# The last turn of y moved ahead of one tile pair's products, and row statistics taken in pairs, in a graph heat-step and layer-norm kernel on eight cores

## The chip, the cores and the metric

The kernel runs on all 8 cores of one Trainium2 chip. The cores do not exchange data: each computes 512 of the 4096 rows of the result. The metric is the device time in microseconds (us) of the slowest core. A core's engines are TensorE (PE, with its weight loads shown as PEld), VectorE (DVE), ScalarE (ACT), GpSimd (POOL) and SyncE (SP), which only issues transfers here.

## The reference

`evecs` is the 4096x4096 matrix `adj` and C is 128. What is computed is

```python
t_eff = jnp.clip(t[0], 1e-08, None)
x_spec = jnp.einsum('nk,nc->kc', evecs, x)
coefs = jnp.exp(-evals * t_eff)[:, None]
out = jnp.einsum('nk,kc->nc', evecs, coefs * x_spec)
x = _layernorm(x + out, axis=-1)        # (x - mean) / sqrt(var + 1e-5), per row of 128
```

## The kernel before

**Work of a core.** Every core reads the whole of `adj` (64 MB) and needs all of `x_spec`, but only its own 512 rows of the second product. The columns of `adj` go in nine blocks, of 256, seven times 512, and 256 columns. For each block the first product sums y (128 channels x the block's columns) over all 4096 rows in `y_ps`. Float32 inputs are split in a high and a low part, each product is three matmuls (high by high, low by high, high by low), and the splits are made on ScalarE (`a_hi`) and VectorE (`a_lo`) chunk by chunk as the data arrive.

**After a block.** ScalarE copies y from PSUM into `y_sb` (`copy_y`, L307), TensorE turns it by transposes into `yt_ps` (`turn_y`, L479), VectorE multiplies by the coefficients into `s_sb` (`scale_y`, L383), ScalarE rounds it into `s_hi` (`spectrum_high`, L314), and VectorE makes the rest `s_lo` (`spectrum_low`, L390). Then `second_product` (L486, L487, L490) adds the block's columns into `o_ps` (128 channels x 512 own rows), one column tile kt of 128 at a time: two matmuls with `s_hi`, and one with `s_lo`. Given a list of tiles, it does all the `s_hi` matmuls first and the `s_lo` ones after them.

**What sets the order.** Every engine's program is written out by hand, and engines meet at semaphores; an engine's program is in order, so a wait holds all that stands behind it on that engine. `plan()` says beside which chunk of the first product each step of the previous block stands. Column tiles 26 to 29 belong to the last block but one (`LAST - 1`, 512 columns), tiles 30 and 31 to the last (`LAST`, 256 columns). `plan()` puts the products of tiles 26 and 27 beside the last two chunks; a step that stands beside a chunk comes behind that chunk's own matmuls, so those of tile 27 come behind the last matmul of the first product. The products of tiles 28 and 29 are left over for the end of TensorE's program, where `turn_y(LAST)` stands behind them, and the products of tiles 30 and 31 behind that.

**The end.** ScalarE copies `o_ps` to SBUF in two halves (L341, `o_sb` is `s_sb`), TensorE turns it in four transposes into rows (L516), and the layer norm follows: VectorE takes statistics of four row tiles u (L412) and aggregates them into mean and variance (L415), ScalarE takes the root (L344), VectorE the reciprocal (L418) and the shift -mean/std (L420). ScalarE then writes row tiles 0 and 1 as scale times row plus bias (L347), and VectorE tiles 2 and 3 as multiply then add (L424). Each half goes out in a transfer of its own: that of ScalarE's rows is issued by ScalarE (L350), that of VectorE's rows by SyncE (L269), which then waits for both.

Of the kernel before, what the change touches and what calls it, by code (L numbers as in the profile page):

```python
# [21 lines left out]
ALU = mybir.AluOpType  # L22
ACT = mybir.ActivationFunctionType

CORES = 8
P = 128
# [3 lines left out]
OT = OWN // P  # L30
# [6 lines left out]
LAST = BLOCKS - 1  # L37
# [14 lines left out]
FIRST_KT = [s // P for s in STARTS] + [KT]  # L52
# [41 lines left out]
def plan():  # L94
# [6 lines left out]
    for b in range(BLOCKS):  # L101
# [14 lines left out]
        for j in range(tiles):  # L116
            if b < LAST - 1 or j < 2:
                add("second", after + second + j, FIRST_KT[b] + j)
# [3 lines left out]
def heat_layernorm(nc, x, adj, evals, t, out):  # L122
    beside = plan()

    with ExitStack() as ctx:
        def sb(name, shape, dt=F32):
            return ctx.enter_context(nc.sbuf_tensor(name, shape, dt))
# [4 lines left out]
        def sem(name):  # L132
            return ctx.enter_context(nc.semaphore(name))
# [17 lines left out]
        coef = sb("coef", [P, KT])  # L151
        eps_sb = sb("eps_sb", [P, 1])

        o_sb = s_sb
        out_sb = y_sb[:].rearrange("p (u c) -> p u c", u=OT)
        stats = sb("stats", [P, OT, 6])
        mean_var = sb("mean_var", [P, OT, 2])
        std = sb("std", [P, OT])
        rstd = sb("rstd", [P, OT])
        shift = sb("shift", [P, OT])  # L160

# [15 lines left out]
        ident_r_ready = sem("ident_r_ready")  # L177
        eps_ready = sem("eps_ready")
        t_ready = sem("t_ready")
        coef_ready = sem("coef_ready")  # L180
        root_tried = sem("root_tried")
        x_hi_ready = sem("x_hi_ready")
        x_lo_ready = sem("x_lo_ready")
# [13 lines left out]
        o_transposed = sem("o_transposed")  # L197
        stats_ready = sem("stats_ready")
        mean_var_ready = sem("mean_var_ready")
        std_ready = sem("std_ready")  # L200
        rstd_ready = sem("rstd_ready")
# [16 lines left out]
        def half(a, k):  # L218
            size = a.shape[-1] // 2
            return a[:, k * size:(k + 1) * size]  # L220

        def loaded(load, start):
# [13 lines left out]
        def own_rows(u):  # L236
            return turn_ps[:, u, :C]
# [44 lines left out]
        def _(act):  # L282
# [59 lines left out]
            act.wait_ge(root_tried, 1)  # L342
            act.wait_ge(mean_var_ready, 1)
            act.activation(std[:], mean_var[:, :, 1], ACT.Sqrt, bias=eps_sb[:]).then_inc(std_ready, 1)  # L344
            act.wait_ge(shift_ready, 1)
# [7 lines left out]
        def _(dve):  # L353
# [55 lines left out]
            spectrum_low(LAST)  # L409
            for u in range(OT):  # L410
                dve.wait_ge(o_transposed, u + 1)
                dve.bn_stats(stats[:, u], own_rows(u)).then_inc(stats_ready, 1)  # L412
            dve.wait_ge(stats_ready, OT)
            for u in range(OT):
                last = dve.bn_aggr(mean_var[:, u], stats[:, u])  # L415
            last.then_inc(mean_var_ready, 1)
            dve.wait_ge(std_ready, 1)
            dve.reciprocal(rstd[:], std[:]).then_inc(rstd_ready, 1)  # L418
            dve.wait_ge(rstd_ready, 1)
            dve.scalar_tensor_tensor(shift[:], mean_var[:, :, 0], -1.0, rstd[:], ALU.mult, ALU.mult  # L420
                                     ).then_inc(shift_ready, 1)
            dve.wait_ge(shift_ready, 1)
            for u in range(OT // 2, OT):
                dve.tensor_scalar(out_sb[:, u], own_rows(u), rstd[:, u:u + 1], shift[:, u:u + 1],  # L424
                                  ALU.mult, ALU.add).then_inc(rows_ready_dve, 1)

        @block.tensor
        def _(pe):
# [80 lines left out]


            second_product([FIRST_KT[LAST] - 2, FIRST_KT[LAST] - 1])
            turn_y(LAST)
            second_product(range(FIRST_KT[LAST], KT))
# [39 lines left out]
```

## Time and profile before

| | us |
|---|---|
| median of three runs (lowest, highest) | 259.15 (258.14, 259.23) |
| the profiled execution's own time | 258.29 |
| span of its slowest core, core 2 | 256.7 |
| spans of the eight cores | 250.4 to 256.7 |
| TensorE busy on core 2 | 233.7 (91%) |
| VectorE busy | 192.3 (75%) |
| ScalarE busy | 168.5 (66%) |

The span runs from a core's first to its last instruction; the profiled time has 1.6 us around it. Busy time is an average over the whole span, and the end of the program looks different from its middle: the last 30 us have almost no transfers any more, and in the last 10 us the engines take turns.

### The profile page before, as it was taken

The page shows a single profiled execution, that of the slowest core. Times are in us where ns is not written, and L with a number is a line of the kernel's source. Part 1 is how long each engine was busy: PE and PEld are TensorE (multiplying, and loading weights), DVE is VectorE, ACT ScalarE, POOL GpSimd, SP SyncE. Part 2 cuts the span into 40 slices and gives each one's busy share as a digit, 9 for nine tenths or more (in the row PEclk, how much of TensorE's full clock was granted, in tenths as well). Part 3 has the DMA queues.
Part 4 walks back from the last instruction along what each step waited for, and adds up shares of the span by engine and source line. Part 5 has one row for each costly group of instructions (what it writes and reads, how often), then busy time and mean ns, then how long its engine had stood idle before and what let it go on. Part 6 is the DMA issues. An engine that isn't in the chain of part 4 may idle for free.

```text
span 256.7 us, 4013 instructions; the slowest of 8 cores (250.4 to 256.7 us)
## 1 busy us (share of the span) xinstructions
PE 233.7 (91%) x1152; PEld 190.9 (74%) x1152; DVE 192.3 (75%) x215; ACT 168.5 (66%) x210; POOL 1.9 (1%) x8
## 2 busy tenths in 40 slices
PE   4599967799959999999999999999999999999971
PEld 2487744568748888888888888888888888889950
DVE  1377856477998898988799779986898699965313
ACT  2379666466876787777777667866787578755112
POOL 2000000000000000000000000000000000000000
PEclk9799999999979999999999999999999999999998
DMA  6999999999999999999999999998999899600001
GB/s 86 281 272 239 293 267 342 325 341 347 338 347 340 345 340 343 345 338 324 346 311 350 306 315 296 342 347 267 313 317 351 286 281 315 223 0 4 0 0 45
DMA packets 14053, 69.75 MB, mean 272 GB/s; under 512 B 1600, under 2 KB 1872, under 8 KB 6992
## 3 DMA queue, kind: packets, MB, share of 16 engines
q1 hardware_dynamic: 13824, 69.34, 83.2%
q8 instruction: 11, 0.18, 0.4%
q0 software_dynamic: 64, 0.02, 0.2%
q10 hardware_dynamic: 144, 0.13, 0.2%
q14 instruction: 10, 0.08, 0.1%
HBM read 69.22 MB, written 0.26 MB: 271 GB/s over the span
## 4 chain that ended last, share of the span: by engine, by line
PE 70%; DMA 16%; SPq 8%; issue 2%; ACT 1%; DVE 1%; ACTq 0%; DVEq 0%
PE y_ps L444 19%; PE y_ps L448 19%; PE y_ps L445 18%; DMA raw<-adj 16%; SPq L245 5%; PE turn_ps L469 4%; SPq L250 3%; PE o_ps L486 3%; PE o_ps L490 3%; PE o_ps L487 3%; PE yt_ps L479 2%; ACT a_hi L293 1%; DVE a_lo L366 0%; ACT y_sb L347 0%; DVE stats L412 0%
## 5 line engine op out<-in xcount | busy, mean ns | idle before, releaser
L366 DVE TENSOR_TENSOR a_lo<-raw,a_hi 128x1024 fp32r<-128x1024 f32 (+1 forms) x142 | 156.2, 1118 | 45.0 <-ACT a_hi L293 41.9
L293 ACT ACTIVATE a_hi<-raw 128x1024 fp32r<-128x1024 f32 (+1 forms) x142 | 136.1, 973 | 65.0 <-PE y_ps L448 38.1
L444 PE MATMUL y_ps<-a_hi,x_hi 128*128 128x512 f32 (+1 forms) x288 | 108.3, 382 | 9.9 <-ACT a_hi L293 9.5
L445 PE MATMUL y_ps<-a_hi,x_lo 128*128 128x512 f32 (+1 forms) x288 | 105.0, 370 | 0.0
L448 PE MATMUL y_ps<-a_lo,x_hi 128*128 128x512 f32 (+1 forms) x288 | 84.1, 375 | 0.8 <-DVE a_lo L366 0.5
L444 PEld LDWEIGHTS y_ps<-a_hi,x_hi 128*128 128x128 f32 x288 | 55.2, 192 | 22.6 <-issue 14.0
L448 PEld LDWEIGHTS y_ps<-a_lo,x_hi 128*128 128x128 f32 x288 | 51.8, 191 | 13.9 <-issue 4.7
L445 PEld LDWEIGHTS y_ps<-a_hi,x_lo 128*128 128x128 f32 x288 | 55.4, 192 | 8.5
L371 DVE TENSOR_TENSOR at_lo<-turn_ps,at_hi 128x512 fp32r<-128x512 f32 x32 | 21.9, 684 | 0.0
L300 ACT ACTIVATE at_hi<-turn_ps 128x512 fp32r<-128x512 f32 x32 | 18.6, 580 | 1.3 <-PE turn_ps L469 1.3
L469 PE MATMUL turn_ps<-ident,raw 128*128 128x128 f32 x128 | 19.2, 272 | 0.0
L469 PEld LDWEIGHTS turn_ps<-ident,raw 128*128 128x128 f32 x128 | 15.9, 140 | 3.8
L486 PE MATMUL o_ps<-at_hi,s_hi 128*128 128x512 f32 x32 | 14.1, 442 | 1.5 <-ACT s_hi L314 1.5
L487 PE MATMUL o_ps<-at_lo,s_hi 128*128 128x512 f32 x32 | 12.5, 392 | 0.0
L490 PE MATMUL o_ps<-at_hi,s_lo 128*128 128x512 f32 x32 | 12.3, 394 | 0.0
L383 DVE TENSOR_TENSOR s_sb<-yt_ps,coef 128x512 f32<-128x512 f32 (+1 forms) x9 | 5.6, 626 | 7.3 <-PE yt_ps L479 7.3
L314 ACT ACTIVATE s_hi<-s_sb 128x512 fp32r<-128x512 f32 (+1 forms) x9 | 5.3, 584 | 6.2 <-DVE s_sb L383 6.2
L360 DVE TENSOR_TENSOR x_lo<-raw,x_hi 128x512 fp32r<-128x512 f32 x8 | 5.5, 688 | 4.1 <-ACT x_hi L285 4.1
L307 ACT ACTIVATE y_sb<-y_ps 128x512 f32<-128x512 f32 (+1 forms) x9 | 4.8, 532 | 4.9 <-PE y_ps L448 4.9
L479 PE MATMUL yt_ps<-ident,y_sb 128*128 128x128 f32 x32 | 5.2, 284 | 2.9 <-ACT y_sb L307 2.9
L486 PEld LDWEIGHTS o_ps<-at_hi,s_hi 128*128 128x128 f32 x32 | 6.1, 189 | 2.2 <-issue 1.7
L479 PEld LDWEIGHTS yt_ps<-ident,y_sb 128*128 128x128 f32 x32 | 4.0, 142 | 4.2 <-issue 3.3
(38 smaller groups left out, 51.1 us busy)
## 6 DMA issues: line engine op xcount, KB each, us to landing
raw<-adj SPq DMA_DIRECT2D x55, 1024.0 KB, 21.4
raw<-adj SPq DMA_DIRECT2D x28, 256.0 KB, 8.5
raw<-x SPq DMA_DIRECT2D x8, 256.0 KB, 7.7
raw<-adj SPq DMA_DIRECT2D x4, 512.0 KB, 13.0
out<-y_sb SPq DMA_DIRECT2D x1, 128.0 KB, 1.9
out<-y_sb ACTq DMA_DIRECT2D x1, 128.0 KB, 2.0
evals_sb<-evals POOLq DMA_DIRECT2D x1, 16.0 KB, 6.1
t_sb<-t POOLq DMA_DIRECT2D x1, 0.5 KB, 7.8
```

What stands on the lines that cost most here:

```text
L293: act.activation(split_chunk(a_hi, c), raw_chunk(c), ACT.Copy).then_inc(a_hi_ready, 1)
L300: act.activation(at_hi[:, kt % TURNED], turn_ps[:, kt % OT], ACT.Copy).then_inc(at_hi_ready, 1)
L366: dve.tensor_tensor(split_chunk(a_lo, c), raw_chunk(c), split_chunk(a_hi, c).bitcast(F32), ALU.subtract).then_inc(a_lo_ready, 1)
L371: dve.tensor_tensor(at_lo[:, kt % TURNED], turn_ps[:, kt % OT], at_hi[:, kt % TURNED].bitcast(F32), ALU.subtract).then_inc(at_lo_ready, 1)
L444: pe.matmul(y, x_hi[:, n], hi[:, columns], start=c == FIRST_CHUNK[b] and i == 0, stop=False)
L445: pe.matmul(y, x_lo[:, n], hi[:, columns], start=False, stop=False)
L448: last = pe.matmul(y, x_hi[:, n], lo[:, columns], start=False, stop=c == FIRST_CHUNK[b + 1] - 1 and i == len(tiles) - 1)
L469: last = pe.transpose(turn_ps[:, kt % OT, u * P:(u + 1) * P], raw[:, own_load(b) % RAW, start:start + P], ident[:])
L479: last = pe.transpose(yt_ps[:, j * C:(j + 1) * C], y_sb[:, j * P:(j + 1) * P], ident[:])
L486: pe.matmul(o_ps[:], spectrum(s_hi, kt), at_hi[:, kt % TURNED], start=False, stop=False)
L487: pe.matmul(o_ps[:], spectrum(s_hi, kt), at_lo[:, kt % TURNED], start=False, stop=False)
L490: pe.matmul(o_ps[:], spectrum(s_lo, kt), at_hi[:, kt % TURNED], start=False, stop=kt == KT - 1).then_inc(second_done, 1)
```

## The change

There are three edits. First, `turn_y(LAST)` moves ahead of the products of tiles 28 and 29. For this tile 27 leaves `plan()` and is written out at the end of TensorE's program, where the last chunk's matmuls still stand ahead of it. Second, VectorE takes the statistics of row tiles 0 and 1, aggregates them, and then does the same for tiles 2 and 3; ScalarE takes two roots of two values each, and VectorE two reciprocals. Third, VectorE's rows become subtract the mean, then multiply by 1/std, so that they need no shift: the shift is computed for ScalarE's two row tiles alone. The buffer `std` is also allocated earlier, and the semaphores `eps_ready` and `std_ready` get other numbers.

```diff
@@ plan
         for j in range(tiles):
-            if b < LAST - 1 or j < 2:
+            if b < LAST - 1 or j < 1:
                 add("second", after + second + j, FIRST_KT[b] + j)
...
+        def pair(a, k):
+            return a[:, k * OT // 2:(k + 1) * OT // 2]
@@ scalar
             act.wait_ge(root_tried, 1)
-            act.wait_ge(mean_var_ready, 1)
-            act.activation(std[:], mean_var[:, :, 1], ACT.Sqrt, bias=eps_sb[:]).then_inc(std_ready, 1)
+            for k in range(2):
+                act.wait_ge(mean_var_ready, k + 1)
+                act.activation(pair(std, k), pair(mean_var, k)[:, :, 1], ACT.Sqrt, bias=eps_sb[:]).then_inc(std_ready, 1)
             act.wait_ge(shift_ready, 1)
@@ vector
-            for u in range(OT):
-                dve.wait_ge(o_transposed, u + 1)
-                dve.bn_stats(stats[:, u], own_rows(u)).then_inc(stats_ready, 1)
-            dve.wait_ge(stats_ready, OT)
-            for u in range(OT):
-                last = dve.bn_aggr(mean_var[:, u], stats[:, u])
-            last.then_inc(mean_var_ready, 1)
-            dve.wait_ge(std_ready, 1)
-            dve.reciprocal(rstd[:], std[:]).then_inc(rstd_ready, 1)
-            dve.wait_ge(rstd_ready, 1)
-            dve.scalar_tensor_tensor(shift[:], mean_var[:, :, 0], -1.0, rstd[:], ALU.mult, ALU.mult
-                                     ).then_inc(shift_ready, 1)
-            dve.wait_ge(shift_ready, 1)
+            for k in range(2):
+                for u in range(k * OT // 2, (k + 1) * OT // 2):
+                    dve.wait_ge(o_transposed, u + 1)
+                    dve.bn_stats(stats[:, u], own_rows(u)).then_inc(stats_ready, 1)
+                dve.wait_ge(stats_ready, (k + 1) * OT // 2)
+                for u in range(k * OT // 2, (k + 1) * OT // 2):
+                    last = dve.bn_aggr(mean_var[:, u], stats[:, u])
+                last.then_inc(mean_var_ready, 1)
+            for k in range(2):
+                dve.wait_ge(std_ready, k + 1)
+                dve.reciprocal(pair(rstd, k), pair(std, k)).then_inc(rstd_ready, 1)
+                dve.wait_ge(rstd_ready, k + 1)
+                if k == 0:
+                    dve.scalar_tensor_tensor(shift[:], pair(mean_var, k)[:, :, 0], -1.0, pair(rstd, k), ALU.mult, ALU.mult
+                                             ).then_inc(shift_ready, 1)
             for u in range(OT // 2, OT):
-                dve.tensor_scalar(out_sb[:, u], own_rows(u), rstd[:, u:u + 1], shift[:, u:u + 1],
-                                  ALU.mult, ALU.add).then_inc(rows_ready_dve, 1)
+                dve.tensor_scalar(out_sb[:, u], own_rows(u), mean_var[:, u, 0:1], rstd[:, u:u + 1],
+                                  ALU.subtract, ALU.mult).then_inc(rows_ready_dve, 1)
@@ tensor
+            second_product([FIRST_KT[LAST] - 3])
+            turn_y(LAST)
             second_product([FIRST_KT[LAST] - 2, FIRST_KT[LAST] - 1])
-            turn_y(LAST)
             second_product(range(FIRST_KT[LAST], KT))
```

Near the end of TensorE's program before, from the last chunk's last matmuls (L448) on; L486, L487 and L490 are the three matmuls of a second product, and L479 is the turn of y:

```order
L448 MATMUL y_ps<-a_lo,x_hi 128x256 x2
L486 MATMUL o_ps<-at_hi,s_hi 128x512
L487 MATMUL o_ps<-at_lo,s_hi 128x512
L490 MATMUL o_ps<-at_hi,s_lo 128x512
L486 MATMUL o_ps<-at_hi,s_hi 128x512
L487 MATMUL o_ps<-at_lo,s_hi 128x512
L486 MATMUL o_ps<-at_hi,s_hi 128x512
L487 MATMUL o_ps<-at_lo,s_hi 128x512
L490 MATMUL o_ps<-at_hi,s_lo 128x512 x2
L479 MATMUL yt_ps<-ident,y_sb 128x128 x2
L486 MATMUL o_ps<-at_hi,s_hi 128x512
L487 MATMUL o_ps<-at_lo,s_hi 128x512
```

The same place of the changed program, whose lines are numbered a few higher (L454, L492, L493, L496, and L485 for the turn):

```order
L454 MATMUL y_ps<-a_lo,x_hi 128x256 x2
L492 MATMUL o_ps<-at_hi,s_hi 128x512
L493 MATMUL o_ps<-at_lo,s_hi 128x512
L496 MATMUL o_ps<-at_hi,s_lo 128x512
L485 MATMUL yt_ps<-ident,y_sb 128x128 x2
L492 MATMUL o_ps<-at_hi,s_hi 128x512
L493 MATMUL o_ps<-at_lo,s_hi 128x512
L492 MATMUL o_ps<-at_hi,s_hi 128x512
L493 MATMUL o_ps<-at_lo,s_hi 128x512
L496 MATMUL o_ps<-at_hi,s_lo 128x512 x2
L492 MATMUL o_ps<-at_hi,s_hi 128x512
L493 MATMUL o_ps<-at_lo,s_hi 128x512
```

The two transposes of y now stand behind tile 27's three matmuls, ahead of the six of tiles 28 and 29; nothing else changes place on TensorE.

The end of VectorE's program before, from the last scaling of y on:

```order
L383 TENSOR_TENSOR s_sb<-yt_ps,coef 128x256
L390 TENSOR_TENSOR s_lo<-s_sb,s_hi 128x256
L412 BN_STATS stats<-turn_ps 128x6 x4
L415 BN_AGGR mean_var<-stats 128x2 x4
L418 RECIPROCAL rstd<-std 128x4
L420 SCALAR_TENSOR_TENSOR shift<-mean_var,rstd 128x4
L424 TENSOR_SCALAR y_sb<-turn_ps,rstd,shift 128x128 x2
```

The same place of the changed program:

```order
L387 TENSOR_TENSOR s_sb<-yt_ps,coef 128x256
L394 TENSOR_TENSOR s_lo<-s_sb,s_hi 128x256
L417 BN_STATS stats<-turn_ps 128x6 x2
L420 BN_AGGR mean_var<-stats 128x2 x2
L417 BN_STATS stats<-turn_ps 128x6 x2
L420 BN_AGGR mean_var<-stats 128x2 x2
L424 RECIPROCAL rstd<-std 128x2
L427 SCALAR_TENSOR_TENSOR shift<-mean_var,rstd 128x2
L424 RECIPROCAL rstd<-std 128x2
L430 TENSOR_SCALAR y_sb<-turn_ps,mean_var,rstd 128x128 x2
```

The four statistics and four aggregations now alternate in pairs, there is a second reciprocal behind the shift, and the rows' TENSOR_SCALAR reads `mean_var` and `rstd` in place of `rstd` and `shift`.

## Rows read from the trace of the kernel before

**Rows 1.** The page: its first line, and the shares of the chain that ended last.

```profile
span 256.7 us, 4013 instructions; the slowest of 8 cores (250.4 to 256.7 us)
...
PE 70%; DMA 16%; SPq 8%; issue 2%; ACT 1%; DVE 1%; ACTq 0%; DVEq 0%
```

**Rows 2.** Timeline of core 2, 244.5 to 248.3 us: start, duration, engine, line, operation, [idle before <-releaser].

```profile
244.25 0.28 PE L448 MATMUL y_ps<-a_lo,x_hi 128*128 128x256 f32 x1
244.36 0.40 PE L486 MATMUL o_ps<-at_hi,s_hi 128*128 128x512 f32 x1
...
244.68 0.38 ACT L307 ACTIVATE y_sb<-y_ps 128x256 f32<-128x256 f32 x1 [4.87 <-PE y_ps L448]
244.83 0.39 PE L490 MATMUL o_ps<-at_hi,s_lo 128*128 128x512 f32 x1
...
245.06 0.40 PE L486 MATMUL o_ps<-at_hi,s_hi 128*128 128x512 f32 x1
...
245.98 0.62 PE L490 MATMUL o_ps<-at_hi,s_lo 128*128 128x512 f32 x2
246.21 0.37 PEld L479 LDWEIGHTS yt_ps<-ident,y_sb 128*128 128x128 f32 x2
246.44 0.38 PE L479 MATMUL yt_ps<-ident,y_sb 128*128 128x128 f32 x2
247.06 0.42 DVE L383 TENSOR_TENSOR s_sb<-yt_ps,coef 128x256 f32<-128x256 f32 x1 [6.46 <-PE yt_ps L479]
247.63 0.42 ACT L314 ACTIVATE s_hi<-s_sb 128x256 fp32r<-128x256 f32 x1 [2.57 <-DVE s_sb L383]
248.15 0.43 DVE L390 TENSOR_TENSOR s_lo<-s_sb,s_hi 128x256 fp32r<-128x256 f32 x1 [0.67 <-ACT s_hi L314]
248.27 0.19 PEld L486 LDWEIGHTS o_ps<-at_hi,s_hi 128*128 128x128 f32 x1 [1.69 <-issue]
248.30 0.47 PE L486 MATMUL o_ps<-at_hi,s_hi 128*128 128x512 f32 x1 [1.48 <-ACT s_hi L314]
```

**Rows 3.** Windows: length, busy time and count of PE, PEld, DVE, ACT, POOL; clock, DMA.

```profile
246.80:248.30 1.50, 0.02 (x2) 0.03 (x1) 0.57 (x2) 0.42 (x1) 0.00 (x0) 1.00 0.00 0
```

**Rows 4.** Timeline of core 2, 250 us to the last issues.

```profile
250.00 0.66 ACT L341 ACTIVATE s_sb<-o_ps 128x256 f32<-128x256 f32 x2 [1.95 <-PE o_ps L490]
250.50 0.54 PEld L516 LDWEIGHTS turn_ps<-ident,s_sb 128*128 128x128 f32 x4 [1.02 <-issue]
...
250.94 0.89 DVE L412 BATCH_NORM_STATS2 stats<-turn_ps 128x6 f32<-128x128 f32 x4 [2.36 <-PE turn_ps L516]
251.93 0.38 DVE L415 BATCH_NORM_AGGREGATE mean_var<-stats 128x2 f32<-128x6 f32 x4
252.40 0.30 ACT L344 ACTIVATE std<-mean_var,eps_sb 128x4 f32<-128x4 f32 x1 [1.75 <-DVE mean_var L415]
252.80 0.18 DVE L418 RECIPROCAL rstd<-std 128x4 f32<-128x4 f32 x1 [0.49 <-ACT std L344]
253.26 0.16 DVE L420 SCALAR_TENSOR_TENSOR shift<-mean_var,rstd 128x4 f32<-128x4 f32 x1 [0.28 <-DVE rstd L418]
253.52 0.81 ACT L347 ACTIVATE y_sb<-turn_ps,shift,rstd 128x128 f32<-128x128 f32 x2 [0.82 <-DVE shift L420]
253.54 0.73 DVE L424 TENSOR_SCALAR y_sb<-turn_ps,rstd,shift 128x128 f32<-128x128 f32 x2
254.34 0.34 SPq L269 DMA_DIRECT2D out<-y_sb  x1
254.41 0.38 ACTq L350 DMA_DIRECT2D out<-y_sb  x1
```

**Rows 5.** Timeline of VectorE alone, narrowed to the first two statistics.

```profile
250.94 0.49 DVE L412 BATCH_NORM_STATS2 stats<-turn_ps 128x6 f32<-128x128 f32 x2 [2.36 <-PE turn_ps L516]
```

**Rows 6.** The page: issues of the two output transfers, KB, us to landing.

```profile
out<-y_sb SPq DMA_DIRECT2D x1, 128.0 KB, 1.9
out<-y_sb ACTq DMA_DIRECT2D x1, 128.0 KB, 2.0
```

More of the change, by code:

```diff
@@ L152, in heat_layernorm @@
         eps_sb = sb("eps_sb", [P, 1])
+        std = sb("std", [P, OT])
         o_sb = s_sb
@@ L157, in heat_layernorm @@
         mean_var = sb("mean_var", [P, OT, 2])
-        std = sb("std", [P, OT])
         rstd = sb("rstd", [P, OT])
-        shift = sb("shift", [P, OT])
+        shift = sb("shift", [P, OT // 2])
         y_ps = ps("y_ps", [P, 2, WIDE])
@@ L177, in heat_layernorm @@
         ident_r_ready = sem("ident_r_ready")
-        eps_ready = sem("eps_ready")
         t_ready = sem("t_ready")
         coef_ready = sem("coef_ready")
+        eps_ready = sem("eps_ready")
         root_tried = sem("root_tried")
+        std_ready = sem("std_ready")
         x_hi_ready = sem("x_hi_ready")
@@ L199, in heat_layernorm @@
         mean_var_ready = sem("mean_var_ready")
-        std_ready = sem("std_ready")
         rstd_ready = sem("rstd_ready")
```

## The prediction

> **What bounds the kernel now.** I read the page's first line and its chain first: the span is 256.7 us, and 70% of the chain is TensorE, 16% input transfers [rows 1]. So the middle is a TensorE and data bound stretch that the change does not touch. What it touches is the end, where each engine waits for the one before it, so I read the timeline of core 2 from the last matmul of the first product on, and then the window between the turn of y and the last products.
>
> The reader is to see this in it. The first product's last matmul ends at 244.53 (244.25 + 0.28), ScalarE starts the copy of y at 244.68 and ends it at 245.06 [rows 2]. TensorE meanwhile works on tile 27 (from 244.36) and then, from 245.06 on, on tiles 28 and 29, and turns y only at 246.44, ended at 246.82 [rows 2]. So y lay ready for about 1.4 us. After the turn comes a relay: scaling on VectorE from 247.06, rounding on ScalarE from 247.63 to 248.05, and the first matmul of tile 30 at 248.30 [rows 2]. TensorE is busy 0.02 us of the 1.50 us in between, at a granted clock of 1.00, its 2.4 GHz level [rows 3]. Behind the last products comes a second relay, the layer norm, where again nearly nothing lies beside anything else [rows 4].
>
> **Part 1: the turn moves ahead of six matmuls.** In before, the six matmuls of tiles 28 and 29 take from 245.06 to 246.44, 1.38 us or 0.23 each [rows 2], all on the chain. In the changed kernel TensorE is free for the turn at the same 245.06, at which ScalarE's copy only ends. Now the turn waits for the copy. The hand-over from ScalarE to a weight load costs 0.12 us in one place (a copy that ends about 250.38, load at 250.50 [rows 4]) and 0.22 in the other (248.05 to 248.27 [rows 2]); a matmul starts 0.03 behind a load that it had to wait for (248.27, 248.30 [rows 2]). So the turn starts between 245.21 and 245.31, I take 245.26: 1.18 us earlier than 246.44. What follows it (scaling, rounding) finds VectorE and ScalarE idle, since their waits there are 6.46 and 2.57 us long [rows 2], so tile 30 comes 1.18 earlier too, at 247.12, if TensorE is free. Behind its two transposes (some 0.24 us of issue) it takes 1.38 us for tiles 28 and 29: 245.26 + 0.24 + 1.38 = 246.88. It is free 0.24 us before it is needed, so the six matmuls are wholly covered and a short idle stays. The cover is thin: did the products take 0.24 us more, each further 0.1 us would come off the gain. `s_lo` is ready as before, 0.28 us after tile 30's first matmul (248.15 + 0.43 against 248.30 [rows 2]), and needed only behind four matmuls of 0.23.
> The ends for this term: a gain of 1.13 (hand-over 0.22) and 1.42 (hand-over 0.12, relay as short, TensorE free at once; then tile 30 comes straight behind tile 29). I take 1.18. Leaving tile 27 out of the planner costs nothing: it stood behind the last chunk's matmuls already, and stands there now.
>
> **Part 2: statistics in pairs.** Statistics start every 0.20 us although each lasts 0.28 (two in 0.49 [rows 5], four in 0.89 [rows 4]), so they overlap. A wait on one's own result breaks this: the fourth ends at 251.83, the first aggregation starts at 251.93 [rows 4]. In before this break is paid once, in the changed kernel twice. Step by step from 250.94: statistics 0 and 1 end at 251.43; aggregations 0 and 1 start at 251.53 and about 251.62 (four in 0.38, so one each 0.07, and the first a little longer [rows 4]); statistics 2 starts about 251.70, or 251.80 if it must wait until the second aggregation ends; statistics 3 ends 0.49 after that, 252.19 (252.29); the last two aggregations start 0.10 later and end at 252.53 (252.63). Before, the last one ends at 252.31. So this costs 0.22, at most 0.32 us.
> The Trainium skill, "VectorE: DVE Perf Modes", section "The DRAIN you can't avoid", says that the semaphore between VectorE operations costs nothing extra, because the pipeline drains behind each one anyway. The trace does not agree for this operation: 0.20 us from start to start without a wait on the result, 0.38 (0.28 + 0.10) with one. By the rule the pair split would cost nothing, and the sum would be 0.22 us lower.
>
> **Part 3: no shift for VectorE's rows.** Call the end of the last aggregation A. Before: root at A + 0.09 for 0.30, reciprocal at A + 0.49 for 0.18, then 0.28 until the shift, which lasts 0.16; VectorE's rows start 0.12 behind that, at A + 1.23, and last 0.73; ScalarE's start at A + 1.21 and last 0.81 [rows 4]. After, the first pair's root is done before A. VectorE runs reciprocal 0 at once (about A - 0.05 to A + 0.13), shift 0 at A + 0.41 to A + 0.57 (the same 0.28 gap), reciprocal 1 from about A + 0.55 (the second root is visible at A + 0.49) to A + 0.73, and its rows 0.28 later at A + 1.01: 0.22 earlier relative to A, which part 2's 0.22 takes back. VectorE's rows end where they ended, about 254.27 less part 1. ScalarE's rows start at A + 0.67, 0.54 less relative to A, 0.32 less in all. The new subtract-and-multiply is not in the trace; I take the 0.73 us for two of the multiply-and-add, the same kind of instruction on the same tiles [rows 4]. Bounds: nothing below (same data), and ScalarE's 0.81 for two above. Roots and reciprocals of two values instead of four: at most the rows' 0.30 and 0.18, hardly less, as a shift of four values takes 0.16 [rows 4].
> **Which transfer ends last.** Before, SyncE issues at 254.34 and lands 1.9 us later, ScalarE at 254.41 and 2.0 later [rows 4, 6]: 256.24 and 256.41. After, ScalarE's is issued 0.32 earlier, SyncE's at the same place. So the end is now SyncE's, 0.17 earlier. Bounds for parts 2 and 3 with it: 0.4 gain (statistics 2 overlaps well and the landing gets shorter, as the two no longer share the engines) and 0.2 loss (0.10 from the statistics, 0.08 from slower rows, 0.19 from longer waits on VectorE). I take 0.17 gain.
>
> **Sum.** 1.18 + 0.17 = 1.35 us. On the profiled execution's own time, 258.29 (a span of 256.7 and 1.6 around it), that gives 256.94. It is the second lowest of the runs shown (258.14 to 259.23); against their median, 259.15, it gives **257.80**. Half a per cent is 1.30 us, about what a measurement of this kernel can tell from no change, so the forecast lies on that edge.
>
> **The rivals.**
> 1. *The pair split eats its gain.* The aggregations hold the statistics back, the reciprocals queue, and parts 2 and 3 together lose 0.2 us. Part 1 stays: 1.18 - 0.2 = 0.98 us, 258.2. For it: a wait on a reciprocal takes 0.28 us here, not 0.10, and there are two such waits now on VectorE's path [rows 4]. Against it: the first has the second root beside it. Chance 0.22.
> 2. *The pair split costs nothing* (the rule above): VectorE's rows come 0.22 earlier and ScalarE's 0.54, and the sum is 1.18 + 0.39 = 1.57 us, 257.6. The rows speak against it. Chance 0.10.
> 3. *TensorE takes tile 30 straight behind tile 29*: hand-overs at their shortest, 1.42 + 0.17 = 1.59 us, 257.55. Chance 0.08.
> 4. *The change hides.* The slowest core changes between executions, and input transfers, not the end, set which; the gain is there on every core, but the middle's variation covers it, and the time is 258.6 to 259.2. Against it: nothing of the end lies beside the middle. Chance 0.08.
> 5. *Slower: the turn blocks TensorE.* The turn now waits at TensorE's head with six matmuls behind it. If ScalarE's copy came late, all of TensorE would stand. The forecast has 0.2 us of such a wait. Each 0.1 us that the copy comes later than 245.06 costs 0.1: at 1.35 us late the kernel is as slow as before, and to be 1.3 us slower it must be 2.65 us late: 260.45. ScalarE was idle 4.87 us before the copy [rows 2] and nothing is queued ahead of it, so I give it 0.04.
> The forecast itself has 0.48.
>
> **How the numbers follow.** Runs of the same kernel are up to 1.09 us apart (258.14 to 259.23), so each case spreads by about 0.6 us around its time. For the forecast a bit over half lies beyond 1.30 us: 0.27 of 0.48. Rival 1 gives 0.06 of 0.22, rivals 2 and 3 0.15 of 0.18, rival 4 0.01: faster 0.50 with rounding. Slower is rival 5's 0.04 and a little of rival 4, 0.05; within 0.5% is the other 0.45. The range goes from the best bound with a good run (1.42 + 0.4 gain, and 0.3 for the runs: 257.0) to rival 1 with a run 0.5 worse (258.7).
>
> **What would show it.** Right: the turn's transposes at 0.1 to 0.3 us behind the end of the y copy; tile 30's first matmul 1.8 to 1.9 us behind that end where it was 3.24; TensorE's wait ahead of it 0.2 to 0.4 us instead of 1.48. From the first statistics to the last aggregation 1.59 us, before 1.37. Two reciprocals, the second followed by a gap of 0.28. ScalarE's transfer issued ahead of SyncE's by about 0.25 us. Wrong: a wait of TensorE ahead of the turn of over 0.5 us; a third gap in VectorE's norm; VectorE's rows ending over 9 us behind the start of the y copy (before 254.27 - 244.68 = 9.59, forecast 8.41).

## The result, and the profile after

| | before | after |
|---|---|---|
| median of twenty runs each (lowest, highest), us | 258.05 (255.76, 260.73) | 256.24 (254.55, 258.41) |
| ratio, 95% interval | | 0.9939 (0.9912 to 0.9967) |
| profiled execution, its own time, us | 258.29 | 256.73 |
| span of its slowest core, us | 256.7 | 255.2 |

The change makes the kernel 0.61% faster, 1.6 us of 258.05, with an interval from 0.9 to 2.3 us. Some executions fall in a slower state, in which the cores of one die show a lower clock; the ratio is that of the means of the others, and so not the quotient of the two medians, which is 0.9930. The absolute time lies below the predicted range of 257.0 to 258.7, and the kernel before is 1.1 us faster over twenty runs than the median of three from which the range was laid out.

The page of the changed kernel, its first line, its chain and its two output issues; the chain's shares are the same within a per cent as in [rows 1]:

```profile
span 255.2 us, 4018 instructions; the slowest of 8 cores (249.9 to 255.2 us)
...
PE 71%; DMA 17%; SPq 7%; issue 2%; DVE 1%; ACT 1%; DVEq 0%; ACTq 0%
...
out<-y_sb ACTq DMA_DIRECT2D x1, 128.0 KB, 2.0
out<-y_sb SPq DMA_DIRECT2D x1, 128.0 KB, 2.2
```

The timeline of its slowest core, core 5, from tile 27's products on (L310 copy of y, L485 its turn, L492, L493, L496 the second products, L387 scaling, L317 and L394 the split):

```profile
244.14 0.40 PE L493 MATMUL o_ps<-at_lo,s_hi 128*128 128x512 f32 x1
...
244.22 0.39 ACT L310 ACTIVATE y_sb<-y_ps 128x256 f32<-128x256 f32 x1 [4.87 <-PE y_ps L454]
244.37 0.39 PE L496 MATMUL o_ps<-at_hi,s_lo 128*128 128x512 f32 x1
244.82 0.20 PEld L485 LDWEIGHTS yt_ps<-ident,y_sb 128*128 128x128 f32 x2 [0.49 <-issue]
244.85 0.41 PE L485 MATMUL yt_ps<-ident,y_sb 128*128 128x128 f32 x2
...
245.09 0.48 PE L492 MATMUL o_ps<-at_hi,s_hi 128*128 128x512 f32 x1
...
245.51 0.42 DVE L387 TENSOR_TENSOR s_sb<-yt_ps,coef 128x256 f32<-128x256 f32 x1 [5.36 <-PE yt_ps L485]
...
246.08 0.42 ACT L317 ACTIVATE s_hi<-s_sb 128x256 fp32r<-128x256 f32 x1 [1.48 <-DVE s_sb L387]
246.11 0.62 PE L496 MATMUL o_ps<-at_hi,s_lo 128*128 128x512 f32 x2
246.60 0.42 DVE L394 TENSOR_TENSOR s_lo<-s_sb,s_hi 128x256 fp32r<-128x256 f32 x1 [0.67 <-ACT s_hi L317]
246.72 0.19 PEld L492 LDWEIGHTS o_ps<-at_hi,s_hi 128*128 128x128 f32 x1 [0.42 <-issue]
246.75 0.47 PE L492 MATMUL o_ps<-at_hi,s_hi 128*128 128x512 f32 x1
```

Against [rows 2] the reader is to see four things. The copy of y ends at 244.61 (244.22 + 0.39) and the turn starts at 244.85, right behind tile 27's products and a hand-over of 0.24 us. Six matmuls of tiles 28 and 29 (the first starts at 245.09, the last two at 246.11) now stand beside scaling and rounding. Tile 30's first matmul comes at 246.75, which is 2.53 us behind the start of the copy; before it was 248.30 - 244.68 = 3.62. And TensorE no longer stands still for 1.48 us there.

The end of the same core, from the first statistics on (L417 statistics, L420 aggregation, L348 root, L424 reciprocal, L427 shift, L351 and L430 the rows):

```profile
249.41 0.50 DVE L417 BATCH_NORM_STATS2 stats<-turn_ps 128x6 f32<-128x128 f32 x2 [2.38 <-PE turn_ps L523]
250.01 0.25 DVE L420 BATCH_NORM_AGGREGATE mean_var<-stats 128x2 f32<-128x6 f32 x2
250.17 0.46 DVE L417 BATCH_NORM_STATS2 stats<-turn_ps 128x6 f32<-128x128 f32 x2
250.35 0.29 ACT L348 ACTIVATE std<-mean_var,eps_sb 128x2 f32<-128x2 f32 x1 [1.22 <-DVE mean_var L420]
250.74 0.25 DVE L420 BATCH_NORM_AGGREGATE mean_var<-stats 128x2 f32<-128x6 f32 x2
251.08 0.30 ACT L348 ACTIVATE std<-mean_var,eps_sb 128x2 f32<-128x2 f32 x1 [0.43 <-DVE mean_var L420]
251.24 0.17 DVE L424 RECIPROCAL rstd<-std 128x2 f32<-128x2 f32 x1 [0.25 <-issue]
251.51 0.16 DVE L427 SCALAR_TENSOR_TENSOR shift<-mean_var,rstd 128x2 f32<-128x2 f32 x1
251.62 0.17 DVE L424 RECIPROCAL rstd<-std 128x2 f32<-128x2 f32 x1
251.77 0.81 ACT L351 ACTIVATE y_sb<-turn_ps,shift,rstd 128x128 f32<-128x128 f32 x2 [0.39 <-DVE shift L427]
251.89 0.73 DVE L430 TENSOR_SCALAR y_sb<-turn_ps,mean_var,rstd 128x128 f32<-128x128 f32 x2
252.65 0.40 ACTq L354 DMA_DIRECT2D out<-y_sb  x1
252.69 0.34 SPq L272 DMA_DIRECT2D out<-y_sb  x1
```

Against [rows 4] the last aggregation ends 1.58 us behind the first statistics instead of 1.37, and both engines' rows and both issues are earlier: ScalarE's issue at 3.24 instead of 3.47, SyncE's at 3.28 instead of 3.40. A wait of 0.25 us ahead of the first reciprocal is new, and the gap of 0.28 behind a reciprocal [rows 4] is 0.10 in both places.

These distances hardly differ between cores. From the copy of y to tile 30 the eight cores of an execution agree to 0.02 us; from the first statistics to the end most lie within 0.1 us of each other, and single cores up to 0.15 above. So their medians can be read to some 0.05 us, where whole runs scatter by some us. The table has the median over the eight cores of one profiled execution each, in us. The first and the last column count from the start of the last copy of y, the others from the start of the first statistics, to the start of the rows on ScalarE (ACT) and VectorE (DVE), to the issues of the two output transfers (by ScalarE, and by SyncE, SP) and to the end of the span. The rows from the fourth on belong to the experiments below.

| kernel | y copy to tile 30 | first statistics to rows ACT / DVE | to issue ACT / SP | to the end | y copy to the end |
|---|---|---|---|---|---|
| before | 3.62 | 2.59 / 2.60 | 3.47 / 3.40 | 5.81 | 12.08 |
| after | 2.53 | 2.36 / 2.48 | 3.25 / 3.28 | 5.76 | 10.95 |
| after, once more | 2.53 | 2.34 / 2.46 | 3.23 / 3.27 | 5.74 | 10.93 |
| turn alone | 2.53 | 2.59 / 2.60 | 3.47 / 3.40 | 5.81 | 11.00 |
| norm alone | 3.62 | 2.34 / 2.46 | 3.23 / 3.27 | 5.75 | 12.02 |
| turn first | 3.03 | 2.34 / 2.46 | 3.23 / 3.26 | 5.74 | 11.32 |
| turn later | 2.94 | 2.34 / 2.47 | 3.23 / 3.27 | 5.75 | 11.34 |
| after, 15 memsets | 2.53 | 2.00 / 2.34 | 2.88 / 3.14 | 5.32 | 10.51 |
| before, 15 memsets | 3.62 | 2.41 / 2.43 | 3.30 / 3.23 | 5.64 | 11.91 |
| turn, subtracting rows | 2.53 | 2.58 / 2.41 | 3.47 / 3.20 | 5.66 | 10.85 |
| one transfer | 2.53 | 2.34 / 2.46 | none / 3.28 | 5.60 | 10.79 |
| turn, pairs | 2.53 | 2.34 / 2.73 | 3.23 / 3.53 | 5.67 | 10.86 |
| memsets, three transfers | 2.53 | 1.99 / 2.34 | 2.88 / 2.82 | 5.31 | 10.50 |

So the end of the program is about 1.1 us shorter on every core, 1.13 in the median: 1.09 by the turn and 0.05 by the norm. A second profiled execution of the changed kernel gives the same to 0.02 us.

### The profile page after: what moved, and what is told of

Read it like the earlier page. It is cut to its first block, busy times and chain, and to the rows that moved or that the text cites. A ratio compares the mean times of both kernels' runs of the same rounds, so it can differ in the third digit from the quotient of the medians.

```text
span 255.2 us, 4018 instructions; the slowest of 8 cores (249.9 to 255.2 us)
## 1 busy us (share of the span) xinstructions
PE 235.1 (92%) x1152; PEld 192.3 (75%) x1152; DVE 192.4 (75%) x216; ACT 168.5 (66%) x211; POOL 1.9 (1%) x8
## 4 chain that ended last, share of the span: by engine, by line
PE 71%; DMA 17%; SPq 7%; issue 2%; DVE 1%; ACT 1%; DVEq 0%; ACTq 0%
PE y_ps L450 19%; PE y_ps L454 19%; PE y_ps L451 19%; DMA raw<-adj 17%; SPq L248 5%; PE turn_ps L475 4%; PE o_ps L492 3%; PE o_ps L496 3%; PE o_ps L493 3%; SPq L253 2%; PE yt_ps L485 2%; ACT a_hi L296 1%; DVE stats L417 0%; DVE a_lo L370 0%; ACT y_sb L310 0%
## 5 line engine op out<-in xcount | busy, mean ns | idle before, releaser
L454 PE MATMUL y_ps<-a_lo,x_hi 128*128 128x512 f32 (+1 forms) x288 | 84.4, 376 | 0.8 <-DVE a_lo L370 0.5
L454 PEld LDWEIGHTS y_ps<-a_lo,x_hi 128*128 128x128 f32 x288 | 52.4, 194 | 13.3 <-issue 4.0
L492 PE MATMUL o_ps<-at_hi,s_hi 128*128 128x512 f32 x32 | 14.3, 445 | 0.0
L493 PE MATMUL o_ps<-at_lo,s_hi 128*128 128x512 f32 x32 | 12.6, 393 | 0.0
L496 PE MATMUL o_ps<-at_hi,s_lo 128*128 128x512 f32 x32 | 12.3, 394 | 0.0
L387 DVE TENSOR_TENSOR s_sb<-yt_ps,coef 128x512 f32<-128x512 f32 (+1 forms) x9 | 5.6, 626 | 7.0 <-PE yt_ps L485 7.0
L317 ACT ACTIVATE s_hi<-s_sb 128x512 fp32r<-128x512 f32 (+1 forms) x9 | 5.3, 585 | 6.5 <-DVE s_sb L387 6.5
L485 PE MATMUL yt_ps<-ident,y_sb 128*128 128x128 f32 x32 | 5.7, 301 | 3.5 <-ACT y_sb L310 3.5
L485 PEld LDWEIGHTS yt_ps<-ident,y_sb 128*128 128x128 f32 x32 | 4.3, 154 | 5.3 <-issue 4.6
L310 ACT ACTIVATE y_sb<-y_ps 128x512 f32<-128x512 f32 (+1 forms) x9 | 4.8, 533 | 4.9 <-PE y_ps L454 4.9
L496 PEld LDWEIGHTS o_ps<-at_hi,s_lo 128*128 128x128 f32 x32 | 6.0, 188 | 1.4
```

Source lines behind the costliest of these rows:

```text
L454: last = pe.matmul(y, x_hi[:, n], lo[:, columns], start=False, stop=c == FIRST_CHUNK[b + 1] - 1 and i == len(tiles) - 1)
L485: last = pe.transpose(yt_ps[:, j * C:(j + 1) * C], y_sb[:, j * P:(j + 1) * P], ident[:])
L492: pe.matmul(o_ps[:], spectrum(s_hi, kt), at_hi[:, kt % TURNED], start=False, stop=False)
L493: pe.matmul(o_ps[:], spectrum(s_hi, kt), at_lo[:, kt % TURNED], start=False, stop=False)
L496: pe.matmul(o_ps[:], spectrum(s_lo, kt), at_hi[:, kt % TURNED], start=False, stop=kt == KT - 1).then_inc(second_done, 1)
```

## The experiments

Each ratio below is against runs of the kernel before that stood beside it. Where none is given there is one profiled execution, which is read by its distances alone.

**The turn alone, and the norm alone.** The first has of the diff only this, the second all but this:

```diff
-            if b < LAST - 1 or j < 2:
+            if b < LAST - 1 or j < 1:
...
+            second_product([FIRST_KT[LAST] - 3])
+            turn_y(LAST)
             second_product([FIRST_KT[LAST] - 2, FIRST_KT[LAST] - 1])
-            turn_y(LAST)
```

> The kernel before with the turn of the last y moved ahead of the products of tiles 28 and 29, and nothing of the norm changed. Theory A (the two traces: the gain is 1.13 us on every core, of which the move of the turn is 1.09): from the start of the last y copy to tile 30's first matmul 2.53 us (before 3.62), to the end of the span about 10.97 (before 12.08), first statistics to the end 5.81 as before; time 1.1 us or 0.42% lower. Theory B (a good part of the measured 1.6 us comes from the norm or from the moved buffer and semaphores): the time falls by under 0.3%, and another stretch of the trace differs from before.

> The changed kernel with the turn put back behind the products of tiles 28 and 29: pairs of statistics, the subtracting rows, the moved buffer and semaphores alone. Theory A: y copy to tile 30 3.62 us as before; first statistics to the end 5.76 (before 5.81), so 0.05 us lower, no difference in time. Theory B: 0.3 to 0.5 us (0.15 to 0.2%) or more lower, in the middle of the span or in the norm.

Measured: ratio 0.9932 (0.9906 to 0.9957) for the turn alone, 0.9998 (0.9967 to 1.003) for the norm alone. The distances are those of theory A to 0.04 us. For the norm, the buffer and the semaphores the traces show 0.06 us less at the end and nothing else, and the times show no gain; their interval, 0.33% to either side, does not exclude the 0.2% of theory B. And the turn alone gives 0.68% where its chain gives 1.08 us, 0.42%, just outside its interval. That is taken up below.

**The turn at other places.** In the changed kernel the turn is put first, or behind tile 28 as well:

```diff
-            second_product([FIRST_KT[LAST] - 3])
             turn_y(LAST)
+            second_product([FIRST_KT[LAST] - 3])
```
```diff
             second_product([FIRST_KT[LAST] - 3])
+            second_product([FIRST_KT[LAST] - 2])
             turn_y(LAST)
-            second_product([FIRST_KT[LAST] - 2, FIRST_KT[LAST] - 1])
+            second_product([FIRST_KT[LAST] - 1])
```

> The changed kernel with the turn ahead of tile 27's products too, right behind the first product. Theory A (the turn starts 0.24 us behind the end of the y copy wherever it stands earlier, and the products behind it then decide): TensorE idles about 0.8 us ahead of the turn, and all nine matmuls of 0.235 us stand behind it, so that they and not the relay are last: y copy to tile 30 about 0.63 + 0.24 + 2.15 = 3.0 us (changed kernel 2.53), the wait ahead of tile 30 is gone. Rival (the relay is still last, the products fit beside it): 2.53 as in the changed kernel.

> The changed kernel with the turn behind tile 27's and tile 28's products, ahead of tile 29's alone. Theory A (each matmul ahead of the turn counts in full once the copy is done; three of 0.23 us less 0.25 for the hand-over that they cover): the turn starts at about y copy + 1.07 us, tile 30 at y copy + 2.95, TensorE idle about 1.2 us ahead of it; 0.4 us slower than the changed kernel. Rival (only the number of matmuls beside the relay counts, three are enough): 2.53.

Turned first, on core 7: the copy of y, the weight load of the turn, and tile 30's first matmul:

```profile
244.91 0.38 ACT L310 ACTIVATE y_sb<-y_ps 128x256 f32<-128x256 f32 x1 [4.87 <-PE y_ps L454]
245.51 0.20 PEld L485 LDWEIGHTS yt_ps<-ident,y_sb 128*128 128x128 f32 x2 [0.96 <-issue]
...
247.93 0.39 PE L492 MATMUL o_ps<-at_hi,s_hi 128*128 128x512 f32 x1
```

The load waits 0.96 us, and tile 30 has no wait noted behind it: nine matmuls, not the relay, are last, 247.93 - 244.91 = 3.02 (theory A: about 3.0). Turned later, on core 2:

```profile
246.64 0.39 ACT L310 ACTIVATE y_sb<-y_ps 128x256 f32<-128x256 f32 x1 [4.87 <-PE y_ps L454]
...
247.71 0.38 PE L485 MATMUL yt_ps<-ident,y_sb 128*128 128x128 f32 x2
...
249.58 0.47 PE L492 MATMUL o_ps<-at_hi,s_hi 128*128 128x512 f32 x1 [0.79 <-ACT s_hi L317]
```

Here the turn waits for nothing (it starts 1.07 us behind the start of the copy), and TensorE waits for ScalarE ahead of tile 30, at 249.58 - 246.64 = 2.94 (theory A: 2.95; its idle time of TensorE, 1.2 us, was too long, the profile notes 0.79). Tile 30 comes 0.5 and 0.4 us later than in the changed kernel, and both programs end about 0.4 us later behind the copy, as theory A had it. The one product ahead of the turn covers the wait for the copy, the two behind it cover the relay, and one product moved either way uncovers one of them.

**A stall that belongs to the instruction stream.** To both kernels this is added, with a buffer `spare` of 15 columns that nothing reads:

```diff
+            for i in range(15):
+                dve.memset(spare[:, i:i + 1], 0.0)
             dve.memset(eps_sb[:], EPS).then_inc(eps_ready, 1)
```

> The changed kernel with 15 tiny memsets more at the start of VectorE's program, into a buffer that nothing reads. VectorE stands still for 0.2 us at the same record of its program in both kernels (its record 443, counted from the start): behind the first reciprocal before, ahead of it after. Theory A (the stall belongs to a place in the instruction stream, as fetching it would): it moves 15 records earlier, into VectorE's wait for the first transposed rows, and is hidden; the reciprocal starts within 0.05 us of the last aggregation's end, where it is 0.25 behind now, the second root becomes what the second reciprocal waits for, VectorE's rows start about 2.33 us behind the first statistics (2.48 now), ScalarE's about 2.1 (2.36 now), the span ends 0.1 to 0.15 us earlier. Rival (the stall belongs to the reciprocal or to the wait ahead of it): nothing moves.

> The kernel before with the same 15 memsets. Theory A: the gap behind the reciprocal falls from 0.28 to 0.10 us, and everything from the first statistics to the end is 0.18 shorter, 5.63 (5.81). Rival (a reciprocal of four values is slow to report): 0.28 and 5.81 as before.

The changed kernel with the memsets, core 1 (L423 aggregation, L427 reciprocal, L352 and L433 the rows):

```profile
250.32 0.50 DVE L420 BATCH_NORM_STATS2 stats<-turn_ps 128x6 f32<-128x128 f32 x2 [2.38 <-PE turn_ps L526]
...
251.65 0.25 DVE L423 BATCH_NORM_AGGREGATE mean_var<-stats 128x2 f32<-128x6 f32 x2
251.82 0.13 DVE L427 RECIPROCAL rstd<-std 128x2 f32<-128x2 f32 x1
...
252.32 0.80 ACT L352 ACTIVATE y_sb<-turn_ps,shift,rstd 128x128 f32<-128x128 f32 x2
252.39 0.17 DVE L427 RECIPROCAL rstd<-std 128x2 f32<-128x2 f32 x1 [0.17 <-ACT std L349]
252.66 0.73 DVE L433 TENSOR_SCALAR y_sb<-turn_ps,mean_var,rstd 128x128 f32<-128x128 f32 x2
253.20 0.37 ACTq L355 DMA_DIRECT2D out<-y_sb  x1
253.47 0.34 SPq L273 DMA_DIRECT2D out<-y_sb  x1
```

The first reciprocal now starts 0.08 us ahead of the last aggregation's end, no longer 0.25 behind it, and the second waits for the root. Before with the memsets, core 0, the reciprocal and the shift:

```profile
253.12 0.18 DVE L421 RECIPROCAL rstd<-std 128x4 f32<-128x4 f32 x1 [0.49 <-ACT std L345]
253.41 0.16 DVE L423 SCALAR_TENSOR_TENSOR shift<-mean_var,rstd 128x4 f32<-128x4 f32 x1
```

The gap between them is 0.11 us (253.12 + 0.18 to 253.41), 0.28 in [rows 4]. So the stall moves with the number of instructions ahead of it, and neither the reciprocal nor its wait owns it. It stands behind VectorE's record 443 (its instructions that left a record, waits among them, counted from the start) in all eight cores of all ten traces without memsets: that record is the reciprocal before, and the last aggregation after.

Its size is the same in both kernels, and larger than the gaps make it look. From the start of record 443 to that of the next record 0.38 to 0.40 us pass in all ten traces. With the memsets the same two instructions stand 0.07 apart in the changed kernel, where VectorE has nothing else to wait for, and 0.22 apart in the kernel before, where it waits for the reciprocal's own end. So the stall costs 0.32 us in the changed kernel, and 0.17 in the kernel before, where the reciprocal covers the rest.

The traces also show a fetch of instructions at this place, though not as the cause. In all eight cores of all thirteen traces one packet of 8 KB starts near it in a queue that the profile calls "instruction": 0.6 to 1.0 us behind the start of the record that follows the stall where there are no memsets, and, with them, 1.5 to 1.8 us ahead of the first statistics, where VectorE waits, 0.6 to 0.9 us behind the end of record 443, there the making of `s_lo`. So it moves with the stall. But it starts when the stall is over, so it is not what VectorE waits for there: **open**. The memsets' buffer also moves the addresses of the buffers behind it, which no run separates from the memsets.

Hidden, the stall gives 0.17 us in the kernel before and 0.44 in the changed one, much more than the 0.1 to 0.15 that I expected: in the changed kernel it is 0.32 long and stands on the way to the shift, so ScalarE's rows and its issue come 0.36 us earlier, and the two issues part (next). The ratio to the kernel before is 0.9929 (0.9896 to 0.9963); the changed kernel without memsets has 0.9939 and 0.9932, so the times do not show these 0.44 us.

**Which edit of the norm pays, and which transfer ends last.** The turn with subtracting rows but no pairs; the changed kernel with one output transfer; the changed kernel with all shifts and multiply-and-add rows, so pairs alone:

```diff
+            dve.scalar_tensor_tensor(shift[:], mean_var[:, :OT // 2, 0], -1.0, rstd[:, :OT // 2], ALU.mult, ALU.mult
+                                     ).then_inc(shift_ready, 1)
+            for u in range(OT // 2, OT):
+                dve.tensor_scalar(out_sb[:, u], own_rows(u), mean_var[:, u, 0:1], rstd[:, u:u + 1],
+                                  ALU.subtract, ALU.mult).then_inc(rows_ready_dve, 1)
```
```diff
+            sp.wait_ge(rows_ready_act, OT // 2)
             sp.wait_ge(rows_ready_dve, OT // 2)
-            sp.dma_start(out[:, OT // 2:], out_sb[:, OT // 2:]).then_inc(out_stored, 16)
-            sp.wait_ge(out_stored, 32)
+            sp.dma_start(out, out_sb).then_inc(out_stored, 16)
+            sp.wait_ge(out_stored, 16)
...
-            act.wait_ge(rows_ready_act, OT // 2)
-            act.dma_start(out[:, :OT // 2], out_sb[:, :OT // 2]).then_inc(out_stored, 16)
```
```diff
-                if k == 0:
-                    dve.scalar_tensor_tensor(shift[:], pair(mean_var, k)[:, :, 0], -1.0, pair(rstd, k), ALU.mult, ALU.mult
-                                             ).then_inc(shift_ready, 1)
+                dve.scalar_tensor_tensor(pair(shift, k), pair(mean_var, k)[:, :, 0], -1.0, pair(rstd, k), ALU.mult, ALU.mult
+                                         ).then_inc(shift_ready, 1)
+            dve.wait_ge(shift_ready, 2)
...
-                dve.tensor_scalar(out_sb[:, u], own_rows(u), mean_var[:, u, 0:1], rstd[:, u:u + 1],
-                                  ALU.subtract, ALU.mult).then_inc(rows_ready_dve, 1)
+                dve.tensor_scalar(out_sb[:, u], own_rows(u), rstd[:, u:u + 1], shift[:, u:u + 1],
+                                  ALU.mult, ALU.add).then_inc(rows_ready_dve, 1)
```

> The kernel before with the turn moved and the subtracting rows, but statistics, roots and reciprocal for all four row tiles at once. Theory A (the pairs cost 0.22 us of VectorE and hide one root and one reciprocal; without them the last aggregation ends at 1.37 us): VectorE's rows start at about 2.38 us behind the first statistics (changed kernel 2.48), ScalarE's at 2.58 (2.36); since the end follows SyncE's transfer, first statistics to the end 5.66 to 5.76 (changed kernel 5.76). Rival (the pairs are what brings the norm's gain): 5.81 or more.

> The changed kernel with one output transfer by SyncE of all four row tiles, issued when VectorE's rows are done, and none by ScalarE. Theory A (both transfers share the 16 DMA engines and need 0.9 us of them from 0.84 us behind SyncE's issue, so that ScalarE's earlier issue buys nothing): first statistics to the end 5.76 us, within 0.05 of the changed kernel. Rival (each transfer lands some 2 us behind its own issue, the half-size ones run beside each other): 0.2 us or more later, as one transfer of double size takes longer.

> The changed kernel with shifts for all four row tiles and VectorE's rows as multiply and add: the pairs without the subtracting rows. Theory A (the second shift and its wait stand on VectorE's path): VectorE's rows start about 0.25 us later than in the changed kernel, at 2.73 us behind the first statistics, SyncE issues at 3.54, the end at 3.54 + 2.2 = 5.75 to 5.8, since ScalarE's transfer is then well ahead; first statistics to the end within 0.05 us of both kernels. Rival (the end follows VectorE's rows one for one): 6.0.

Each of the two norm edits without the other ends earlier than both together: 5.66 and 5.67 us behind the first statistics, 5.76 and 5.74 with both (the cores of the first lie between 5.60 and 5.73). For the pairs alone VectorE's rows start 0.25 us later than in the changed kernel, and yet the end is 0.09 earlier; its rows of VectorE and its issues on core 3:

```profile
252.40 0.73 DVE L430 TENSOR_SCALAR y_sb<-turn_ps,rstd,shift 128x128 f32<-128x128 f32 x2
252.90 0.38 ACTq L354 DMA_DIRECT2D out<-y_sb  x1
253.20 0.34 SPq L272 DMA_DIRECT2D out<-y_sb  x1
```

The turn with subtracting rows came as theory A had it (rows at 2.41 and 2.58, forecast 2.38 and 2.58, the end at 5.66, forecast 5.66 to 5.76). Both theories of the transfers missed. One transfer of double size, issued at the same 3.28, ends 0.16 us earlier than the two (0.14 than in the second execution of them), where theory A had no change and the rival a loss. For the pairs alone theory A had put the end at 5.75 to 5.8 and the rival at 6.0. What does fit is read from the transfers' packets (median of the cores, us behind the first statistics):

| kernel | issues SP, ACT | first packet SP, ACT | last packet of all | end | end behind the first issue |
|---|---|---|---|---|---|
| before | 3.40, 3.47 | 4.22, 4.58 | 5.17 | 5.81 | 2.41 |
| after | 3.28, 3.24 | 4.10, 4.23 | 5.05 | 5.76 | 2.52 |
| after, memsets | 3.14, 2.88 | 4.09, 3.73 | 4.68 | 5.32 | 2.44 |
| turn, subtracting rows | 3.20, 3.47 | 4.02, 4.38 | 4.97 | 5.66 | 2.46 |
| turn, pairs | 3.53, 3.23 | 4.44, 4.08 | 5.03 | 5.67 | 2.44 |
| one transfer | 3.28 | 4.09 | 4.97 | 5.60 | 2.33 |

Packets of the two transfers together take 0.95 us from the first to the last in each of the five kernels with two, wherever the second issue falls within 0.3 us. So the end follows the first issue, 2.41 to 2.46 us behind it, and the second may come 0.3 later for nothing. The changed kernel is the exception: its issues stand 0.04 us apart, and it ends 2.52 us behind the first. Its ScalarE issues first, but its packets start 0.99 behind that issue instead of 0.85, behind SyncE's first packet, and end last (5.04, SyncE's 4.91). The mixing of the packets does not cost the 0.1: they too take 0.95 us. Of it 0.01 to 0.04 lies ahead of the first packet (0.86 us behind the first issue; 0.82 where SyncE issues first, 0.85 where ScalarE does), and 0.07 behind the last one, from where the end is 0.71 us away, against 0.64 in the kernel before, with memsets, with the pairs alone and with one transfer. Why that last stretch is longer is open: the turn with subtracting rows has 0.71 too, with issues 0.27 us apart. The norm edits together bring the first issue 0.16 us forward and lose 0.11 of it on this way.

**The version that the experiments point to.** The changed kernel with the memsets, and VectorE's two row tiles sent in a transfer each:

```diff
-            sp.wait_ge(rows_ready_dve, OT // 2)
-            sp.dma_start(out[:, OT // 2:], out_sb[:, OT // 2:]).then_inc(out_stored, 16)
-            sp.wait_ge(out_stored, 32)
+            for u in range(OT // 2, OT):
+                sp.wait_ge(rows_ready_dve, u - OT // 2 + 1)
+                sp.dma_start(out[:, u:u + 1], out_sb[:, u:u + 1]).then_inc(out_stored, 16)
+            sp.wait_ge(out_stored, 48)
```

> The changed kernel with the 15 memsets, and with SyncE sending VectorE's two row tiles in a transfer each, the first as soon as its rows are ready. Theory A (a transfer's data start about 0.85 us behind SyncE's issue and three quarters of the output are then under way before the last one): the last issue at 3.16 us behind the first statistics, the end at 3.16 + 2.17 less some 0.1 for its half size, 5.2 to 5.3 us (with the memsets alone 5.32). Rival (issues that lie close to ScalarE's get in each other's way, as 0.04 us apart they took 2.48 us to the end instead of 2.17): 5.4 to 5.5, slower than with the memsets alone. Time against the kernel before: 1.55 us of the end, 0.6%.

> The changed kernel itself, timed once more beside the kernel before. Theory A (all that changed is the end, 1.13 us or 0.44% on every core): ratio 0.9956, its interval holds that. Rival (the change also makes the part ahead of the end 0.4 to 0.5 us shorter, which the three ratios so far, 0.9929 to 0.9939, would allow): ratio 0.994 or less again.

The third transfer brings nothing: 5.31 us against 5.32 with the memsets alone, where theory A had 5.2 to 5.3 and the rival 5.4 to 5.5. The first issue came only 0.06 us earlier (2.82 against ScalarE's 2.88), and SyncE's last one at 3.27, later than the 3.14 of its single transfer; the end stands 2.49 us behind the first issue. The ratio is 0.9912 (0.9879 to 0.9945), the lowest of all, though its interval holds those of the others; its end is 1.58 us shorter than before, of which the memsets hold 0.44 and the transfers 0.01.

The changed kernel once more gave 0.9932 (0.9904 to 0.996). The chain's 0.9956 lies in that interval at its edge, and so does the rival's. To look closer I took the mean of all eight cores' spans over the runs that each ratio uses, against the same of the kernel before, which averages over cores as well: the turn alone is 1.47 us shorter (its chain says 1.08), the changed kernel 1.58 (1.13), the changed kernel with the memsets 1.47 (1.57), with memsets and three transfers 1.82 (1.58), the norm alone 0.22 (0.06). The standard errors are 0.13 to 0.30 us. Two of them ask for 0.4 us more than the chain, which is 2 to 2.4 standard errors, two for 0.2 more and one for 0.1 less, within their errors. **Open:** whether anything ahead of the end became shorter. The profiles, one execution of each kernel whose y copies start anywhere from 237 to 247 us, cannot tell it.

## Why the prediction was right or wrong

- **Base and range: wrong.** The step that failed is "The range goes from the best bound with a good run ... to rival 1 with a run 0.5 worse", with its base of 259.15, the median of three runs, and the 1.09 us between them taken as the scatter of the kernel. Twenty runs of the same kernel lie between 255.76 and 260.73, 4.97 us apart, with a median of 258.05. The forecast of 1.35 us from that base is 256.70, 0.46 above what was measured; the chain's 1.13 gives 256.92. So the range lay too high and was too narrow; the forecast gain of 1.35 lies inside the interval of the measured one, 1.6 us (0.9 to 2.3).
- **The move of the turn: mechanism right, size 0.09 too large.** Forecast 1.18 us, measured 1.09. The turn was to start 0.15 to 0.25 us behind the copy, 0.20 was taken, and it starts 0.24 behind it; from the turn to tile 30 it is 1.90 us, before 1.86 (its two transposes take 0.41 us together when TensorE had to wait for them, 0.38 in [rows 2]). The cover held, with little to spare: at 0.23 us a matmul TensorE was free at 246.57 and started tile 30 at 246.75, 0.18 us of idle time where 0.24 was forecast. The profile notes no wait of TensorE there, and 0.42 us for the weight load, which was 1.69 before. One sign of the prediction did not fit its own times: tile 30 "1.8 to 1.9 us behind that end", of the copy, is 247.12 - 245.06 = 2.06 by them, and 2.14 was measured; 1.86 counts from the turn. Rival 3, tile 30 straight behind tile 29, did not come.
- **The cost of the pairs: right.** The last aggregation ends at 1.58 us, forecast 1.59, before 1.37. The price is that of a wait on one's own result; the rule of the Trainium skill, "VectorE: DVE Perf Modes", section "The DRAIN you can't avoid", by which a semaphore costs nothing extra, and which is measured there on eight copies, does not hold for these statistics. Rival 2, a gain of 1.57 us by that rule, fell with it.
- **Reciprocal and shift: wrong in how.** I read the 0.28 us behind the reciprocal as its price and put it twice on the path. It is 0.10, and the other 0.18 is what shows of a stall that stands at a fixed place in VectorE's instructions. In the changed kernel the stall falls ahead of the first reciprocal, which came at A + 0.25 instead of A - 0.05 (A is the end of the last aggregation). The two errors nearly cancelled, by luck: VectorE's rows at A + 0.90 (forecast A + 1.01), ScalarE's at A + 0.78 (forecast A + 0.67). So VectorE's rows end 8.40 us behind the start of the y copy, forecast 8.41, for the wrong reasons. ScalarE's transfer was to be issued 0.25 us ahead of SyncE's, and was 0.04 ahead.
- **Which transfer ends last: wrong.** "So the end is now SyncE's, 0.17 earlier" took a fixed time from each issue to its landing. Both transfers count on one semaphore, so the profile's two landing times are not those of one transfer each; by the packets ScalarE's ends last in both kernels (5.17 before; 5.04 after, SyncE's 4.91). The first issue decides, and the end came 0.05 earlier. The norm's part was 0.05, within its bounds of 0.2 loss to 0.4 gain.
- **The sum.** 1.35 us forecast, 1.13 on every core's end, 1.6 (0.9 to 2.3) in the times. The likeliest case, a gain at the edge of half a per cent, is what happened; 1.13 lies between the forecast's 1.35 and rival 1's 0.98. Rival 4, a hidden gain, is excluded by the interval, and rival 5 did not come: the copy is not late. How the 1.6 of the times and the 1.13 of the traces go together stays open, as said above.

## What to carry to other kernels

In a relay between engines at a program's end, place each piece of independent work by what it covers: here one product covers the wait for a copy and two cover a relay of 1.9 us, and one piece too many on either side costs 0.4 us. A base from three runs of a program on eight cores says little about an absolute time; distances from a common event in the trace are good to 0.05 us and show what an edit did where whole runs cannot. Before an edit is credited with a shorter wait on VectorE, see whether the gap moves when a few idle instructions are put ahead of it: a stall may be owned by its place in the program.

## What the runs showed of the hardware

- VectorE stood still at one place of its instruction stream, behind record 443 in every trace without memsets: 0.38 to 0.40 us from that record to the next, 0.07 or 0.22 without the stall. 15 memsets of one column put at its start moved it into a wait: 0.17 us gained at the end in the kernel before, 0.44 in the changed one. An "instruction" packet of 8 KB moved with it.
- Two output transfers of 128 KB whose issues stand 0.07 to 0.30 us apart take 0.95 us of packets together and end 2.41 to 2.46 us behind the first issue; 0.04 us apart, with the same 0.95 us of packets, they end 2.52 behind it, and one of 256 KB 2.33.
- In the changed kernel ScalarE issued its transfer 0.04 us ahead of SyncE's, and its packets both started and ended 0.13 us behind SyncE's.
- A hand-over from ScalarE to a waiting weight load took 0.21 us (244.61 to 244.82), with two semaphores ahead of it on TensorE.
